# Another order of work in the opening of a two-layer decoder, and the last scaling and add of half the tokens on ScalarE and GpSimd

**Profile.** The page is one execution under the profiler, slowest core; times in us unless marked ns, Lnnn a source line. Parts: engine busy times, 40 slices in busy tenths (PEclk is TensorE's granted clock), DMA queues, the critical chain, the costliest instruction groups (busy, mean ns, idle before and its releaser), DMA issues. The chain is left out here.

```text
span 665.9 us, 14897 instructions
## 1 busy us (share of the span) xinstructions
PE 623.1 (94%) x5771; PEld 468.7 (70%) x5771; DVE 557.0 (84%) x1166; ACT 459.2 (69%) x774; POOL 311.6 (47%) x414
## 2 busy tenths in 40 slices
PE   8998799999998898899999998999999889999993
PEld 6777689999988864233333367799989788677773
DVE  4878799999998758998887458999999993888887
ACT  2675788887877465456667757787878897866661
POOL 1576348575566750222210238297988876010001
PEclk9999999999999999999999999999999999999997
DMA  8200000000008001000000021211010000000001
GB/s 261 93 1 1 2 1 1 2 1 2 1 2 253 2 12 46 9 1 1 1 1 1 1 64 33 64 33 33 1 34 2 1 1 2 1 2 1 2 1 32
DMA packets 11101, 16.84 MB, mean 25 GB/s; under 512 B 1548, under 2 KB 8856, under 8 KB 10776
## 3 DMA queue, kind: packets, MB, share of 16 engines
q1 hardware_dynamic: 10888, 15.89, 8.0%
q10 hardware_dynamic: 144, 0.01, 0.0%
HBM read 10.13 MB, written 0.52 MB: 16 GB/s over the span
## 5 line engine op out<-in xcount | busy, mean ns | idle before, releaser
L1013 ACT ACTIVATE BIG<-BIG,PBIAS 128x512 f32<-128x512 f32 x208 | 143.6, 710 | 39.8 <-DVE BIG L1098 39.4
L1058 DVE TENSOR_TENSOR RM<-PS,RM 128x512 f32<-128x512 f32 x192 | 128.0, 676 | 19.9 <-ACT BIG L1033 16.5
L1033 ACT ACTIVATE BIG<-PS 128x512 f32<-128x512 f32 x208 | 119.8, 580 | 27.9 <-PE PS L948 23.9
L1098 DVE TENSOR_TENSOR BIG<-BIG,PS 128x512 f32<-128x512 f32 x200 | 131.7, 677 | 0.7 <-PE PS L994 0.7
L924 POOL TENSOR_TENSOR BIG<-BIG 128x512 f16<-128x512 f32 x96 | 111.7, 1165 | 11.0 <-ACT BIG L1018 4.0
L946 PE MATMUL PS<-QH,CT 128*128 128x256 f16 (+1 forms) x408 | 111.2, 273 | 3.7 <-DVE RM L1055 2.2
L976 PE MATMUL PS<-VN,BIG 128*128 128x129 f32 x832 | 111.7, 277 | 0.0
L948 PE MATMUL PS<-QH,CT 128*128 128x256 f16 (+1 forms) x408 | 111.2, 273 | 0.0
L947 PE MATMUL PS<-QL,CT 128*128 128x256 f16 (+1 forms) x408 | 111.2, 272 | 0.0
L1719 ACT ACTIVATE BIG<-PS 128x1024 f32<-128x1024 f32 (+3 forms) x96 | 73.7, 811 | 45.4 <-PE PS L1659 45.2
L976 PEld LDWEIGHTS PS<-VN,BIG 128*128 128x128 f32 x832 | 101.0, 191 | 0.9
(11 more groups left out here) (384 smaller groups left out, 1266.4 us busy)
## 6 DMA issues: line engine op xcount, KB each, us to landing
BIG<-BIG SPq DMA_DIRECT2D x2, 2048.0 KB, 8.6
VN<-in_ctx SPq DMA_DIRECT2D x1, 1664.0 KB
VN<-in_ctx SPq DMA_DIRECT2D x1, 1536.0 KB, 10.4
BIG<-in_L_ffn_W SPq DMA_DIRECT2D x6, 256.0 KB, 3.3
XN<-in_L_ffn_W SPq DMA_DIRECT2D x6, 256.0 KB, 2.9
BIG<-BIG SPq DMA_DIRECT2D x32, 32.0 KB, 1.8
XT<-in_L_ffn_W SPq DMA_DIRECT2D x4, 256.0 KB, 3.5
SQUARES<-in_squares SPq DMA_DIRECT2D x1, 960.0 KB, 6.5
```

The lines of the kernel that those rows point to most:

```text
L1013: act.activation(slot(b), slot(b), ACT.Exp, bias=PBIAS[0:rows_of(chunk(b)[1]), :]).then_inc(s_pr, 1)
L1033: act.activation(slot(b), score_bank(b), ACT.Copy).then_inc(s_scc, 1)
L1058: dve.tensor_tensor(r, score_bank(b), r, ALU.max).then_inc(s_ring, 1)
L1098: dve.tensor_tensor(s2, s2, m.unsqueeze(1).broadcast_to([P, 2, QW]), ALU.subtract).then_inc(s_sub, 1)
```

**Timings so far.**

- median of 3 runs: 667.93 us (667.92 to 668.09)
- the profiled execution's own time: 667.91 us
- span of its records: 665.9 us, mean granted TensorE clock 0.995
- TensorE busy: 623.1 us, 94%
- VectorE busy: 557.0 us, 84%
- ScalarE busy: 459.2 us, 69%
- GpSimd busy: 311.6 us, 47%

**Task.**

```python
# first block: x is the layer norm of the layer-normed input
q, k, v = x @ Wq + bq, x @ Wk + bk, x @ Wv + bv
out_f = local_attn(windows(q, False), windows(k, False), windows(v, False))[:, :, 1, :]
out_r = local_attn(windows(q, True), windows(k, True), windows(v, True))[:, :, 1, :]
out = jnp.concatenate([out_f, out_r], axis=2) @ Wfb + bfb
out = layer_norm(out + x, g2, b2)
return jax.nn.gelu(out @ Wo + bo, approximate=False)
...
# last block: mixture of 8 experts, then
mean = out.mean(axis=-1, keepdims=True)
var = ((out - mean) ** 2).mean(axis=-1, keepdims=True)
out = (out - mean) * jax.lax.rsqrt(var + LN_EPS) * gamma + beta
...
x = x + _L0_attn_ref(_layernorm(x, axis=-1), ...)
x = x + _L0_xattn_ref(ctx_1024, _layernorm(x, axis=-1), ...)
x = x + _L0_ffn_ref(_layernorm(x, axis=-1), ...)
x = x + _L1_attn_ref(_layernorm(x, axis=-1), ...)
x = x + _L1_xattn_ref(_layernorm(x, axis=-1), ctx_1024, ...)
x = x + _L1_ffn_ref(_layernorm(x, axis=-1), ...)
```

**Patch.** Opening: the first stream of constant products has 32 instead of 48; the streams of 5 and 9 around the sums of chunk 0 are gone; the one of 6 stays. Projection 7 writes to PSUM bank 7 instead of 6. On TensorE the sums of chunk 0 go ahead of the scores of chunk 1. On ScalarE the repeat of the reciprocals of chunk 0 goes ahead of piece 7, and the biased residual ahead of the first context round. On VectorE the products of chunk 2 go behind the reciprocals, the adding up and the division of chunk 0. Tail: VectorE no longer makes `last_gain(0)`; ScalarE scales the centred first half in four instructions, and GpSimd adds it to the residual in one, ahead of the second half's inverse root; the first store waits for GpSimd's add.

```diff
--- before.py
+++ after.py
@@ -293,7 +293,7 @@
         CHUNKS = 3
         CW = (TOKENS + 2) // CHUNKS
         TW = CW // 3
-        WARM = 48
+        WARM = 32
         at = KT * P
         LQ, LK, LV = (work(at + i * PADW, PADW) for i in range(3))
         at += 3 * PADW
@@ -314,7 +314,7 @@
                 "local_recip_spread", "local_values", "local_values_added", "local_out", "local_joined",
                 "local_residual_biased"))
         PIECES = [(0, 0), (1, 0), (0, 1), (1, 1), (2, 0), (0, 2), (1, 2), (2, 1), (2, 2)]
-        PIECE_BANK = (3, 4, 5, 6, 7, 6, 7, 6, 7)
+        PIECE_BANK = (3, 4, 5, 6, 7, 6, 7, 7, 7)
         CENTRES = [slice(c * CW, (c + 1) * CW) for c in range(CHUNKS)]
         SUMS_BANK = (6, 7, 3)
 
@@ -570,16 +570,14 @@
             opening_turn(pe, 0)
             project(pe, 0)
             project(pe, 1)
-            keep_clock(pe, 0, WARM // 8)
+            keep_clock(pe, 0, 6)
             opening_turn(pe, 1)
             local_scores(pe, 0)
             for n in range(2, 7):
                 project(pe, n)
+            local_sums(pe, 0)
             local_scores(pe, 1)
             project(pe, 7)
-            keep_clock(pe, 0, 5)
-            local_sums(pe, 0)
-            keep_clock(pe, 0, 9)
             local_spread(pe, 0)
             project(pe, 8)
             join(pe, 0)
@@ -615,10 +613,10 @@
             local_exp(act, 0)
             keep_piece(act, 5)
             keep_piece(act, 6)
+            local_repeat(act, 0)
             keep_piece(act, 7)
+            bias_residual(act, 0)
             round_lots(act, range(0, 1))
-            local_repeat(act, 0)
-            bias_residual(act, 0)
             keep_piece(act, 8)
             round_lots(act, range(1, 4))
             local_exp(act, 1)
@@ -649,10 +647,10 @@
             local_products(dve, 0)
             local_shift(dve, 0)
             local_products(dve, 1)
-            local_products(dve, 2)
             local_invert(dve, 0)
             local_add_up(dve, 0)
             local_divide(dve, 0)
+            local_products(dve, 2)
             local_shift(dve, 1)
             early_statistics(dve, 2, 0)
             local_shift(dve, 2)
@@ -2329,6 +2327,11 @@
             for i in range(1, PAIRS):
                 for k in range(UPP):
                     gelus(i, k)
+            act.wait_ge(s_grs, NORMS_BEFORE + QUARTERS + 1)
+            act.wait_ge(s_gc, QUARTERS + 1)
+            for t in half_tiles(0):
+                done = act.activation(SH[:, t, :], SH[:, t, :], ACT.Identity, bias=0.0, scale=RS[:, t:t + 1])
+            done.then_inc(s_sg, 1)
 
         def expert_dve(dve):
             def across(v):
@@ -2491,7 +2494,6 @@
             last_centre(0)
             accumulate(PAIRS - 1, UPP - 1)
             last_statistics(1)
-            last_gain(0)
             last_centre(1)
             last_gain(1)
 
@@ -2505,12 +2507,19 @@
             pool.wait_ge(s_ga, APPLIES_BEFORE + QUARTERS)
             pool.tensor_tensor(X[:, :, :], X[:, :, :], over_tokens(R["L1_ffn_beta"]), ALU.add).then_inc(s_pb, 1)
             last_rstd(0)
+            pool.wait_ge(s_sg, 2)
+            pool.wait_ge(s_pb, 3)
+            pool.tensor_tensor(X[:, own_half(0), :], X[:, own_half(0), :], SH[:, own_half(0), :],
+                               ALU.add).then_inc(s_pb, 1)
             last_rstd(1)
 
         def store(sp):
             to = out[0].rearrange("(t p) d -> p t d", p=P)
             for h in range(2):
-                sp.wait_ge(s_gg, QUARTERS + h + 1)
+                if h == 0:
+                    sp.wait_ge(s_pb, 4)
+                else:
+                    sp.wait_ge(s_gg, QUARTERS + 1)
                 sp.dma_start(to[:, own_half(h), :], X[:, own_half(h), :]).then_inc(s_out, 16)
             sp.wait_ge(s_out, 32)
```

**Estimate beforehand.** The prediction took chains of small steps on several engines at the span's two ends to set the time, attention stages untouched. 667.9 less 0.5 (opening) and 0.7 (tail) gave 666.7 us, range 665.6 to 667.9.

**Effect.** New time over old: 1.0056, so slower.

The changed kernel took 671.76 us (median of 20 executions, 667.6 to 678.7); the kernel before, in the same comparison, 667.92 us (20 executions, 666.96 to 668.68). The ratio is 1.0056, with a 95% interval of 1.0041 to 1.0072: slower by 0.56%. One of the 20 executions, 678.7 us, belongs to the slow state; without it the median is 671.75 us. The spread is news as well: executions of the kernel before lie within 1.7 us, those of the changed one over 11 us, and 13 of 20 are above 671.4 us. The profiled execution took 673.35 us, its span is 671.4 us (before 665.9), its mean granted TensorE clock 0.983 (before 0.995).

A forecast was written before the change was run, and what follows sets the result against it.

The forecast's parts named there:

- The start of the opening: Opening, first PE stream: 16 constant products fewer save 2.4 us; first turn through shift come about 1.5 us sooner.
- The opening's sum: Opening: division about 2.2 us sooner, less 1.35 to 2.1 us for chunk-2 products; gains 0.1 to 0.9, taken 0.5.
- the strongest way to slower: Chunk-2 products take 2.69 us, clock loss returns 1.5 us, tail gains nothing: about 669.4 us; slower by over 0.2%: 0.09.
- the thinner stream: Opening, TensorE: with fewer constant products the PE stream loses its full clock and gives 1.5 us back.
- the slow case: Whole kernel: full-length chunk-2 products, lost clock in the opening and no tail gain make about 669.4 us; chance 0.09.
- The tail: Kernel's end: VectorE loses a 1.14 us scale-and-add, replaced on ScalarE and GpSimd; 0.7 us of it gained.
- The statistics beside it: Tail, VectorE: 0.87 us of statistics and GpSimd's add of about 1.5 us both read SBUF and may stretch each other.

**Why the prediction was wrong.**

The forecast was 666.7 us, 1.2 us less than before; the kernel took 671.76 us, 3.8 us more.

**The main cause.** TensorE stood still for 2.32 us in the opening, and its granted clock then fell to half for about 10 us. The products of chunk 2 were moved behind the division of chunk 0 on VectorE. That put 2.3 us of work ahead of the shift of chunk 1, so its exponential ended at 31.16 us instead of 29.89, while TensorE was through with the scores of chunk 2 at 28.89 instead of 29.79. TensorE, which had waited 0.15 us for that exponential, now waited 2.32 us. The exponential need not even be late for that: with the short wait filled and the long one left it ended at 29.33 us, sooner than before, but the scores ended at 27.06, and TensorE waited 2.31 us. In the profiled execution of the changed kernel the granted clock fell from 1.00 to 0.50 (2.4 to 1.2 GHz) at 34 us and stayed there past 44 us, and the first attention stage began 5.35 us later. With the products alone put back the kernel took 665.68 us, 6.1 us less, with no fall there. With the late order kept and both of TensorE's new waits filled with constant products it took 667.15 us; with the 20 products in the long wait left out and the other 9 kept, 672.6 us. Those 20 products, whose result nobody reads, are thus worth 5.4 us, and not by starting anything sooner: the work behind the wait starts at 29.40 us with them and at 29.38 without, and only its clock differs.

The Trainium skill, page "TensorE: Matmul & The Clock Gate", section "What's actually happening", says that "the default state is throttled, and activity releases the throttle". By that rule a wait of TensorE can cost more than its own length; this case's traces agree: every stretch of half clock in the opening comes behind a wait that the kernel before does not have, and the median falls by 5.4 us when the long one is filled.

**The start of the opening.** The forecast was that 16 constant products fewer end the first stream 2.4 us sooner and bring the first turn and all up to the first shift about 1.5 us forward. In the pair of traces the stream ends 1.8 us sooner (7.68 us instead of 9.48; the price of 0.147 us was read from the last 33 of its 48 products) and the first shift starts at 14.07 us instead of 15.56, as forecast. Part of that is the execution: the stream of 48 took 8.03 us in the trace before and 7.18 us in that with the new tail alone, whose first shift starts at 14.71 us. Over all profiled executions the first shift starts at 14.71 to 15.56 us with 48 products and at 13.92 to 14.12 with 32.

**The step that failed.** The opening's sum was made on VectorE alone: start and sums of chunk 0 bring the division 2.2 us sooner, the products of chunk 2 take back 1.35 to 2.1 us, net 0.1 to 0.9 us. It never asked when the scores of chunk 2 and the exponential of chunk 1 would meet on TensorE, and gave the granted clock no term. The half clock stood only in the sentence on the strongest way to slower, at 1.5 us, laid to the thinner stream of products and not to a wait. Measured in the trace of the changed kernel it is the two falls together that cost 5.8 us. The parts of the 5.35 us by which the first attention stage came later are:

- Up to the first shift 1.49 us less (14.07 against 15.56).
- From there to the shift of chunk 1 it is 10.76 us before (15.56 to 26.32) and, with both waits filled and the clock full, 11.84 (13.94 to 25.78): the order itself costs 1.08 us.
- The changed kernel takes 13.53 us there (14.07 to 27.60): the half clock from 20.4 to 23.8 us costs 1.69 us.
- From the shift of chunk 1 to the first attention product it is 18.00 us before, 17.95 with both waits filled, and 22.07 in the changed kernel: the wait and the half clock behind it cost 4.07 us. That the cost lies in the clock and not in the wait itself is shown by the 17.95: in all three traces the sums of chunk 1 start 3.6 us after that shift.

At full clock the sum nearly holds, but by luck. The division starts 2.75 us sooner (23.14 against 25.89) where 2.2 were forecast, and the products take 2.29 us where 1.35 to 2.1 were forecast, so that the shift of chunk 1 comes 0.54 us sooner. Both terms were put too small, and one makes up for the other. The sum for the slow case was off as well: by its own terms the opening would lose 2.69+1.5-2.2=2.0 us, which makes 669.9 us and not 669.4.

**What the opening is worth without the falls.** About nothing: 667.15 us with both waits filled, 667.05 us with the old opening and the new tail. The traces say why: 32 products instead of 48 bring the first shift some 1.2 us forward (an estimate from three profiled executions with 48, 14.71, 15.40 and 15.56 us, and five with 32, 13.92 to 14.12), and the order takes 1.08 back. With the products put back, the new opening is worth 1.4 us (667.05-665.68), in spite of a fall near 21 us; the intervals of the two (0.9979 to 0.9997 and 0.9954 to 0.9991 of the kernel before) overlap.

**The tail.** The forecast was 0.7 us of the 1.14 us of the removed scale-and-add. The tail alone took 667.05 us against 667.74 before, ratio 0.9988 (0.9979 to 0.9997): 0.7 us, and 0.86 us in the trace (second statistics to last add 3.99 us instead of 4.85). Its terms were sized a little differently than they came out. GpSimd's add took 1.26 us (estimated 1.5). The statistics beside it, feared to stretch, took 0.87 us as before. What was lost was 0.2 us in a tiny instruction (adding epsilon, 0.38 instead of 0.17 us; it ended just as GpSimd's add did) and 0.1 us until the inverse root began.

The Trainium skill, page "SBUF — State Buffer", section "Who interferes with whom", says that a VectorE instruction with at most one SBUF input, outside its two-port modes, does not contend with GpSimd, while one with two SBUF inputs contends with a GpSimd instruction that reads SBUF. The traces agree on both: the statistics, with one input, stayed at 0.87 us though GpSimd's add ran beside their second half, and the products, with two, took 2.3 us and once 3.22 beside GpSimd's subtractions, where three of them took 1.35 us alone.

**What stays open.** Why some executions of the same program fall and others do not: 13 of 20 of the changed kernel are above 671.4 us and the fastest took 667.6. Which one falls cannot be read ahead from these traces. With only the 20 products in the long wait, 8 of 10 executions were at 670.2 us or below, but two took over 675 us; in one of them the products of chunk 2 took 3.22 us, TensorE waited 0.38 and 0.46 us elsewhere, and the clock fell all the same. The fall near 21 us has no single cause shown: it vanished both with 9 products in the 0.93 us wait ahead of it and, in the one execution profiled, with the first stream at 48 again and that wait left in. A short fall between 82 and 92 us, in the first attention stage, shows in the changed kernel and also in the one with the old opening and the new tail, and in neither the kernel before nor the one with both waits filled; its cause was not tested.

**What to carry to other kernels.**

When an instruction is moved on one engine, compute for every other engine on the chain when its two inputs now meet, and look for the place where TensorE stands still: here a wait that grew from 0.15 to 2.32 us cost 5.4 us of the median, which 20 constant products in the wait gave back. Constant products that seem removable can be what keeps the clock; take them out only together with the waits around them, and test in many executions, since the loss shows in some and not in others. Of two places for a piece of VectorE work, the one in an existing wait beats the one on the chain: ahead of the reciprocals the products took 2.68 us beside GpSimd while the division waited for TensorE anyway, and the kernel took 665.68 us; behind the division they took 2.29 us, put the shift of chunk 1 off by as much, and even with both waits filled the kernel took 667.15 us.

**What the hardware showed that was not expected.**

The half clock did not begin with the wait but after it, once work had resumed: the wait of the changed kernel ended at 31.21 us, the clock was 1.00 until 34 us and 0.50 from there to 44 us, with TensorE 9.82 of 10 us busy; with the short wait filled and the long one left, the wait ended at 29.38 us and the fall came near 30.5; with the first stream at 48 again it ended at 30.86 and the fall came near 33.8. And the loss comes in steps: single executions of the changed kernel gather near 667.7, 669.2, 671.7, 672.6, 673.4 and 677.2 us, with mean granted clocks of 0.993, 0.990, 0.985, 0.985, 0.983 and 0.978.
